# Transformer pair with a routed expert layer: scatter weights on GpSimd, another order on the SyncE queue, a tail transfer per tile

### What does this kernel compute?

```python
def _L1_ffn_ref(hidden_states, gate_w, w1, w2, sw1, sw2, sw3):
    x = hidden_states.reshape(-1, H)                       # 2048 x 512
    scores = softmax(einsum('th,eh->te', x, gate_w))
    topk_w, topk_idx = lax.top_k(scores, 2)                # two of eight experts
    topk_w = topk_w / (topk_w.sum(-1, keepdims=True) + 1e-20)
    cw = zeros((T, 8)).at[arange(T)[:, None], topk_idx].add(topk_w)
    def body(acc, ew):
        w1e, w2e, cwe = ew
        g, u = split(x @ w1e, 2, axis=-1)                  # 512 -> 2 x 352
        return acc + cwe[:, None] * (silu(g) * u @ w2e)
    moe = scan(body, zeros_like(x), (w1, w2, cw.T))
    shared = silu(x @ sw1.T) * (x @ sw2.T) @ sw3.T
    return moe + shared

x = x + _L0_xattn_ref(_layernorm(x), ctx)
x = x + _L0_ffn_ref(_layernorm(x), ...)
x = x + _L1_xattn_ref(_layernorm(x), ctx, ctx, ...)
x = x + _L1_ffn_ref(_layernorm(x), ...)
```

### Which lines change?

GpSimd itself computes the second weights, four tiles at a time, each as soon as the first scatters of these four tiles have landed. The four groups of scatters have a semaphore each. SyncE stores the result of groups 0 and 1 before it waits for the scatters, and GpSimd stores groups 2 and 3. Each tile's tail (2 words a row) is loaded right after the turn of its rows, on the same semaphore. Experts 2 and 3 are loaded by ScalarE's queue when the last up product of the shared expert is done, experts 4 and 5 by SyncE behind its first three turns, experts 6 and 7 by ScalarE in four pieces each. The places of the experts in SBUF change with it.

```diff
--- before.py
+++ after.py
@@ -243,7 +243,7 @@
             sem("a_" + n) for n in ("bias", "valid", "rowmax", "negmax", "rscale"))
         a_scores, a_masked, a_probs, a_probsT_psum, a_probsT, a_readout, a_rinv, a_resid = (
             sem("a_" + n, 1) for n in ("scores", "masked", "probs", "probsT_psum", "probsT", "readout", "rinv", "resid"))
-        out_stored = sem("out_stored")
+        out_stored, last_stored = sem("out_stored"), sem("last_stored")
         weights_loaded, c_hi, c_lo = sem("weights_loaded"), sem("c_hi"), sem("c_lo")
         c_gram = sem("c_gram")
         c_proj, c_copied = sem("c_proj"), sem("c_copied", 4)
@@ -273,7 +273,8 @@
         d_logits, d_route, d_exp, d_weights = (sem("d_" + n) for n in ("logits", "route", "exp", "weights"))
         d_place = sem("d_place")
         d_chosen, d_counts, d_slots, d_tile_expert = (sem("d_" + n) for n in ("chosen", "counts", "slots", "tile_expert"))
-        d_scattered = sem("d_scattered")
+        SG = 4
+        scattered = [sem(f"scattered{i}") for i in range(TILES // SG)]
         d_gate_ps, d_up_ps, d_silu = (sem("d_" + n) for n in ("gate_ps", "up_ps", "silu"))
         d_prod, d_hhi, d_hlo = sem("d_prod", 2), sem("d_hhi"), sem("d_hlo", 2)
         d_y_ps, d_acc = sem("d_y_ps", 2 * GT), sem("d_acc", GT)
@@ -281,7 +282,6 @@
         row_stored, row_turned = ([sem(f"row_{n}{i}") for i in range(2)] for n in ("stored", "turned"))
         t_thi, t_tlo = sem("t_thi"), sem("t_tlo", 1)
         x_loaded = [loads[2 + i] for i in range(XR)]
-        tail_loaded = loads[5]
         h_turned = [loads[6 + i] for i in range(2)]
         d_weighted = sem("d_weighted")
         t_y_added, t_y_left = [sem(f"t_y_added{h}") for h in range(2)], sem("t_y_left", YR)
@@ -289,7 +289,7 @@
         t_gu, t_silu, t_h = sem("t_gu"), sem("t_silu"), sem("t_h", 2)
 
         def x_turns(i):
-            return loaded_inputs(2) + 16 * (i // XR) + 16
+            return loaded_inputs(2) + 32 * (i // XR) + 32
 
         def h_turns(i):
             return loaded_inputs(6) + 16 * (i // 2) + 16
@@ -339,11 +339,20 @@
 
             return not isinstance(t, int) or 0 <= t < TILES
 
-        HOME = [5, 6, 0, 1, 2, 3, 4, 7]
+        HOME = [5, 6, 2, 3, 0, 1, 4, 7]
         RING_DONE = 16 * (FC // RAW)
 
-        def expert_weights(e):
-            return (experts[:, HOME[e], :].rearrange("p (k u) -> p k u", k=KC), split_w[e].rearrange("k p u -> p k u"))
+        def load_expert(engine, e, pieces, signal):
+            to = experts[:, HOME[e], :].rearrange("p (k s u) -> p s k u", k=KC, s=pieces)
+            weights = split_w[e].rearrange("k p (s u) -> p s k u", s=pieces)
+            for s in range(pieces):
+                engine.dma_start(to[:, s], weights[:, s]).then_inc(signal, 16)
+
+        def store_group(engine, m, signal):
+            for h, o in enumerate(outs):
+                columns = slice(h * DIM // len(outs), (h + 1) * DIM // len(outs))
+                engine.dma_start(o[0:TOK, :].rearrange("(t p) d -> p t d", p=P)[:, m * GT:(m + 1) * GT, :],
+                                 x_res[:, m * GT:(m + 1) * GT, columns]).then_inc(signal, 16)
 
         block = top.enter_context(nc.Block())
 
@@ -445,8 +454,8 @@
                 sp.dma_start(row_store[t * P:(t + 1) * P, :], parts).then_inc(row_stored[t % 2], 16)
 
             def load_part(e, k, s):
-                to, weights = expert_weights(e)
-                sp.dma_start(to[:, k, s * UNIT:(s + 1) * UNIT], weights[:, k, s * UNIT:(s + 1) * UNIT]).then_inc(loads[e], 16)
+                part = slice((2 * k + s) * UNIT, (2 * k + s + 1) * UNIT)
+                sp.dma_start(experts[:, HOME[e], part], split_w[e, k, :, s * UNIT:(s + 1) * UNIT]).then_inc(loads[e], 16)
 
             parts_left = [(e, k, s) for e in range(2) for k in range(KC) for s in range(2)]
             for s in range(-1, TILES + 2):
@@ -459,10 +468,16 @@
             for i in range(2):
                 sp.wait_ge(row_stored[i], 16 * (TILES // 2))
             sp.dma_start(xn_all[:, :, 0:DIM].bitcast(F16), row_store.rearrange("(t p) d -> p t d", p=P)).then_inc(d_filled, 16)
+            for m in range(GROUPS - 2):
+                sp.wait_ge(d_acc, done(d_acc, m * GT + GT - 1))
+                store_group(sp, m, out_stored)
+
             def turn_rows(i):
                 if i >= XR:
                     sp.wait_ge(t_gu, i - XR + 1)
-                sp.dma_start_transpose(xgT[:, i % XR], sorted_x[i * P:(i + 1) * P, 0:DIM].bitcast(F16)).then_inc(x_loaded[i % XR], 16)
+                rows = sorted_x[i * P:(i + 1) * P, :]
+                sp.dma_start_transpose(xgT[:, i % XR], rows[:, 0:DIM].bitcast(F16)).then_inc(x_loaded[i % XR], 16)
+                sp.dma_start(tail[:, i, :], rows[:, DIM:ROW]).then_inc(x_loaded[i % XR], 16)
 
             def turn_hidden(i):
                 sp.wait_ge(t_tlo, done(t_tlo, i))
@@ -470,17 +485,18 @@
                     sp.wait_ge(t_y, i - 1)
                 sp.dma_start_transpose(thT[:, i % 2], th_parts[:, i % 2].rearrange("p s c -> p (s c)")).then_inc(h_turned[i % 2], 16)
 
-            sp.wait_ge(d_scattered, 16 * TOP_K * TILES)
-            sp.dma_start(tail[:], sorted_x.rearrange("(i p) w -> p i w", p=P)[:, :, DIM:ROW]).then_inc(tail_loaded, 16)
+            for i in range(TILES // SG):
+                sp.wait_ge(scattered[i], 16 * SG * TOP_K)
             for i in range(XR):
                 turn_rows(i)
-            for e in (2, 3):
-                sp.dma_start(*expert_weights(e)).then_inc(e23_loaded, 16)
+            for e in (4, 5):
+                load_expert(sp, e, 1, e45_loaded)
             for i in range(SLOTS):
                 turn_hidden(i)
                 if i + XR < SLOTS:
                     turn_rows(i + XR)
-            sp.wait_ge(out_stored, 16 * GROUPS * len(outs))
+            sp.wait_ge(out_stored, 16 * (GROUPS - 2) * len(outs))
+            sp.wait_ge(last_stored, 16 * 2 * len(outs))
             for h in range(len(outs)):
                 sp.wait_ge(t_y_added[h], 16 * SLOTS)
 
@@ -570,27 +586,31 @@
             pool.wait_ge(d_filled, 48 + 16)
             pool.wait_ge(d_slots, 1)
             for c in range(TOP_K):
-                pool.wait_ge(d_weighted, c + 2)
                 for t in range(TILES):
                     at = c * TILES + t
+                    if c and t % SG == 0:
+                        pool.wait_ge(scattered[t // SG], 16 * SG)
+                        pool.tensor_scalar(xn_all[:, t:t + SG, WEIGHT].bitcast(F32),
+                                           slot_f32[:, TOP_K + c, t:t + SG].unsqueeze(2), 1.0 / WS, None,
+                                           ALU.mult).then_inc(d_weighted, 1)
+                    if t % SG == 0:
+                        pool.wait_ge(d_weighted, 2 + (t // SG + 1 if c else 0))
                     pool.indirect_dma_start(
                         sorted_x, bass.IndirectOffsetOnAxis(slot_u32[:, at:at + 1], 0), xn_all[:, t, :], None,
-                    ).then_inc(d_scattered, 16)
+                    ).then_inc(scattered[t // SG], 16)
 
             half = [slice(h * DIM // len(outs), (h + 1) * DIM // len(outs)) for h in range(len(outs))]
-            for m in range(GROUPS):
-                pool.wait_ge(d_acc, done(d_acc, m * GT + GT - 1))
-                if m == GROUPS - 1:
-                    pool.memset(th[:, HID:3 * P], 0.0).then_inc(filled, 1)
-                for h, o in enumerate(outs):
-                    pool.dma_start(o[0:TOK, :].rearrange("(t p) d -> p t d", p=P)[:, m * GT:(m + 1) * GT, :],
-                                   x_res[:, m * GT:(m + 1) * GT, half[h]]).then_inc(out_stored, 16)
-
-            for pair_loaded in (e23_loaded, e45_loaded, e67_loaded):
-                pool.wait_ge(pair_loaded, RING_DONE + 32)
+            pool.wait_ge(d_acc, done(d_acc, (GROUPS - 1) * GT - 1))
+            store_group(pool, GROUPS - 2, last_stored)
+            pool.wait_ge(d_acc, done(d_acc, TILES - 1))
+            pool.memset(th[:, HID:3 * P], 0.0).then_inc(filled, 1)
+            store_group(pool, GROUPS - 1, last_stored)
+
+            for pair_loaded, pieces in ((e23_loaded, 1), (e45_loaded, 1), (e67_loaded, 4)):
+                pool.wait_ge(pair_loaded, RING_DONE + 32 * pieces)
                 pool.sem_inc(experts_in_order, 1)
-            pool.wait_ge(out_stored, 16 * GROUPS * len(outs))
-            pool.wait_ge(tail_loaded, loaded_inputs(5) + 16)
+            pool.wait_ge(out_stored, 16 * (GROUPS - 2) * len(outs))
+            pool.wait_ge(last_stored, 16 * 2 * len(outs))
             for i in range(SLOTS):
                 pool.wait_ge(t_ycopy, done(t_ycopy, i))
                 for h, o in enumerate(outs):
@@ -1122,8 +1142,8 @@
                 hidden_silu(q)
                 hidden_high(q)
             act.wait_ge(d_up_ps, 3 * GROUPS)
-            for e in (4, 5):
-                act.dma_start(*expert_weights(e)).then_inc(e45_loaded, 16)
+            for e in (2, 3):
+                load_expert(act, e, 1, e23_loaded)
```

(21 more changed lines are left out.)

### What did one profiled run look like?

One profiled execution on the slowest core, in us unless ns is written; L12 is line 12 of the kernel. 1 busy time (PEld: TensorE's weight loads), 2 busy tenths in 40 slices (PEclk: granted clock), 3 DMA queues, 4 the chain that ended last, 5 costly groups with the idle time before them and its releaser, 6 DMA issues. The chain is left out here.

```text
span 926.6 us, 12792 instructions
## 1 busy us (share of the span) xinstructions
PE 823.8 (89%) x4175; PEld 437.5 (47%) x4175; DVE 488.5 (53%) x871; ACT 272.2 (29%) x438; POOL 282.6 (31%) x240
## 2 busy tenths in 40 slices
PE   4787777799999999999979998997976999999993
PEld 3455433244444444486634443543443555555551
DVE  4489679838777887553447887733220221112210
ACT  1222221224545545463102222311111332233321
POOL 1011043401001000000026773066112555555554
PEclk9989997899999999999999999998997999999998
DMA  9911013336987988678035787734999988899984
GB/s 305 364 39 64 34 69 106 69 140 195 270 249 234 247 235 251 207 239 296 1 108 116 175 193 177 250 150 189 260 397 254 131 134 131 130 132 131 136 118 59
DMA packets 190085, 161.78 MB, mean 175 GB/s; under 512 B 141264, under 2 KB 155344, under 8 KB 190032
## 3 DMA queue, kind: packets, MB, share of 16 engines
q1 hardware_dynamic: 172976, 129.31, 52.2%
q0 software_dynamic: 14944, 22.85, 12.3%
q10 hardware_dynamic: 2112, 8.91, 2.4%
HBM read 71.11 MB, written 57.35 MB: 139 GB/s over the span
## 5 line engine op out<-in xcount | busy, mean ns | idle before, releaser
L684 PE MATMUL bank<-xT,wq 128*128 128x512 f16 (+1 forms) x768 | 175.4, 383 | 2.6 <-DVE xT L1266 2.6
L601 POOL DMA_INDIRECT out<-xn,tail x78 | 121.1, 1553 | 117.7 <-ACT xn L1143 56.8
L903 PE MATMUL bank<-experts,xgT 128*128 x468 | 140.2, 313 | 2.5 <-DMA xgT<-sorted_x 2.1
L904 PE MATMUL bank<-experts,xgT 128*128 x468 | 140.2, 313 | 0.0
L684 PEld LDWEIGHTS bank<-xT,wq 128*128 128x128 f16 x768 | 75.7, 99 | 96.3 <-issue 4.5
L1625 DVE SCALAR_TENSOR_TENSOR th<-bank,tg 128x352 f32<-128x352 f32 x39 | 20.5, 524 | 152.0 <-ACT tg L1132 152.0
L921 PE MATMUL bank<-experts,thT 128*128 x351 | 84.1, 386 | 13.0 <-DMA thT<-th_parts 11.1
L502 POOL TENSOR_SCALAR vareps<-meanvar 128x2 f32<-128x2 f32 (+1 forms) x16 | 5.8, 361 | 291.5 <-DVE meanvar L1250 220.1
L697 PE MATMUL bank<-wq,fT_hi 128*128 128x512 f16 x192 | 76.2, 397 | 19.8 <-DVE fT_lo L1327 16.7
L697 PE MATMUL bank<-wq,fT_lo 128*128 128x512 f16 x192 | 76.3, 397 | 0.0
L848 PE MATMUL bank<-xT,sw_split 128*128 128x512 f16 (+1 forms) x288 | 65.5, 389 | 6.0 <-DVE hp L1498 6.0
(11 more groups left out here) (195 smaller groups left out, 1268.5 us busy)
## 6 DMA issues: line engine op xcount, KB each, us to landing
unit_f<-in_experts SPq DMA_DIRECT2D x36, 544.0 KB, 4.9
split_w<-unit_split SPq DMA_DIRECT2D x36, 544.0 KB, 3.7
sorted_x<-pad_row SPq DMA_DIRECT2D x3, 3341.0 KB, 25.3
raw<-in_ffn SPq DMA_DIRECT2D x12, 768.0 KB, 4.3
experts<-split_w ACTq DMA_DIRECT2D x4, 2176.0 KB, 23.4
experts<-split_w SPq DMA_DIRECT2D x16, 272.0 KB, 3.2
experts<-split_w SPq DMA_DIRECT2D x2, 2176.0 KB, 19.0
x_res<-in_x SPq DMA_DIRECT2D x8, 512.0 KB, 9.8
```

The costliest lines, as they stand in the source:

```text
L601: pool.indirect_dma_start(o, bass.IndirectOffsetOnAxis(tail[:, i, 0:1], 0), ty[:, i % YR, half[h]], None, compute_op=ALU.add,).then_inc(t_ ...
L684: last = pe.matmul(bank[at][:], wq[:, c, (t * KC + k) * P:(t * KC + k + 1) * P], part[:, k, bass.ds(g * GW, GW)], start=(k == 0 and part i ...
L903: pe.matmul(bank[2 * half][:, 0:HID], rows, experts[:, home, at:at + HID], start=first, stop=end)
L904: last = pe.matmul(bank[2 * half + 1][:, 0:HID], rows, experts[:, home, at + HID:at + 2 * HID], start=first, stop=end)
```

### What were the times without the change?

| what | value |
| --- | --- |
| time, median of 3 runs (lowest to highest) | 931.65 us (927.15 to 931.92) |
| the profiled execution: time, span | 928.38 us, 926.6 us |
| TensorE busy over the span | 823.8 us (89%) |
| VectorE / ScalarE / GpSimd busy | 488.5 / 272.2 / 282.6 us |
| granted TensorE clock, mean | 0.962 |
| share of the chain that ended last: turned rows awaited | 2% |
| one load of an expert (2176 KB) by ScalarE's queue, issue to landing | 23.4 us median |
| one load of an expert by SyncE's queue, issue to landing | 19.0 us median |
| the one transfer of all 39 tails, issue to landing | 8.9 us |

### What was expected?

TensorE was taken to set the pace, broken by two stalls; whether the first's 8.5 us survive was left to the second, expected to end likeliest 8 us earlier. Sum -8 us: 923.5 us, between 913 and 932.

### Did it help?

The kernel now needs 0.75% less time.

The changed kernel takes 923.0 us (median of 8 runs, 921.17 to 928.02) beside 930.94 us (8 runs, 927.15 to 933.52): ratio 0.9925, 95% interval 0.9899 to 0.9952. The profiled execution has a span of 919.4 us, 7.2 us less than before. Its last tile's matmuls end at 905.8 us; before they ended at 913.2 us, and not at 907, where the chain that ended last leaves TensorE.

The account below looks back on a forecast made before the run.

Parts of the forecast that it names:

- the stall in the shared expert: In the shared expert VectorE holds products back for scatters and second weights: TensorE idles 6.0 us, slow clock costs 2.5 us.
- The first term: In the shared expert, moving weights to GpSimd saves about 8.5 us; tiles can begin near 671 us instead of 679.
- The second term: In the first tiles, TensorE's wait for turned values ends 5 to 12 us earlier, likeliest 8.
- the second stall: In the first tiles turned hidden values are awaited 11.1 us, turned rows take 20.43 us to land, DMA engines being full.
- The stores: Two megabytes of stores go into the scatter, ahead of the first tiles: about 5 us at 400 GB/s.
- The tails: In every tile, tail loads (8.9 us for all 39) add 0.23 us to 5.5 us, DMA 0.92, so no loss.
- The small pieces: In the first tiles, experts 6 and 7 in small pieces may let turns through sooner; no separate size given.
- The way to slower: In SyncE's queue, experts 4 and 5 delay hidden turn 0 and row turn 3 to near 716 us; kernel 940 us.

### Why the time came out as predicted, and not quite by the sum predicted

**Main cause.** The change made the kernel 7.0 us faster by the ratio (0.9925 of 930.9 us is 923.9; the medians are 7.9 us apart) because the last of the six expert loads (13 MB in all, as they are issued at the start of the tiles) lands 7.8 us earlier: 92.0 us after the first scatter instead of 99.8. The turns that the first tiles need travel beside these loads. They are held up until the loads are through, and TensorE with them; after that a tile takes 5.52 us in every kernel. The loads are through earlier for two reasons, and both are needed. They start 7.5 us earlier, since the stall in the shared expert is gone and ScalarE reaches its loads sooner (with that stall put back they still started 3.0 us earlier than before, now with SyncE's). And SyncE has issued its first three turns of rows by then, with no stores and no transfer of all tails beside them or ahead of them, so that the loads still take 43 us and no more. One profiled execution of each kernel, in us after the first scatter:

| kernel | first expert load issued | last expert load landed | between | end | median time |
| --- | --- | --- | --- | --- | --- |
| changed | 49.3 | 92.0 | 42.7 | 313.5 | 923.0 |
| changed, experts 6 and 7 in two whole transfers | 49.0 | 91.1 | 42.1 | 315.0 | 924.4 |
| changed, but second weights on VectorE again | 53.8 | 96.5 | 42.7 | 318.1 | 926.2 |
| before | 56.8 | 99.8 | 43.0 | 319.9 | 930.9 |
| changed, but one transfer of all tails ahead of the turns | 49.4 | 101.9 | 52.5 | 323.5 | 929.2 |
| changed, but stores of groups 0 and 1 by GpSimd | 49.0 | 103.5 | 54.5 | 325.1 | 933.0 |
| before, with only the second weights on GpSimd | 49.0 | 112.1 | 63.1 | 335.4 | 939.7 |

Where all three turns are issued ahead of the first load, the loads take 42 to 43 us; where the load comes before the third turn (the last three rows), they take 52 to 63. The end comes 220 to 224 us after the last landing in all seven. (The kernel that issues the loads of experts 6 and 7 only after the third tile has another course and is told below.) The medians follow the same order but for one place, as a single execution can lie some us off its median (the last row's by 9 us).

The end of the shared expert does not set the time by itself. With only the second weights moved to GpSimd it came just as early as in the changed kernel (63.7 and 64.1 us after the first scatter), and the kernel took 939.7 us, in ratio 0.76% more than before (interval 0.44% to 1.08%): ScalarE's expert loads had come forward and met stores, tails and turns, and three turns took 51 us to issue in the profiled execution. With the weights put back on VectorE in the changed kernel the shared expert ended 9.1 us later, and the time was 926.2 us, 3 us more, with intervals that overlap. The parts do not add: undone one at a time, the weights, the tails and the stores cost 3, 6 and 10 us, and all together 8. What pays is that turns of rows come first and alone.

**The first term: 8.5 us from the stall in the shared expert.** The prediction took 6.0 us of waiting and 2.5 us of slow clock. Right in size: from the first scatter to the end of the shared expert it was 72.6 us and is 64.1, and TensorE, busy 17.22 of 22 us at 0.84 of its clock there, is busy all 22 at 1.00. As a contribution to the end it was worth 3 us by the run that put the weights back on VectorE, and worse than nothing alone.

**The second term, which is the whole of the predicted sum: the second stall, in the first tiles, ends 5 to 12 us earlier, likeliest 8.** Right: the second down product starts at 704.3 us instead of 711.8 (the row of before below), and from there both kernels run at 5.52 us a tile.

```profile
711.80 1.94 PE bank L921 x9
```

The prediction said that this stall ends when the bulk loads leave, and that is what the runs show: in six of the seven kernels of the table TensorE's first down product starts 0.3 to 0.8 us after the last expert load has landed. In the kernel before it started earlier, and TensorE then waited for turned rows, which landed 0.6 us after the last load. Right as well was that loads would start about 8 us earlier (7.5 us); that they would run against the first turns was not. With experts 6 and 7 loaded in two whole transfers TensorE's wait changed from 14.8 us for ScalarE's silu to 17.0 us for turned hidden values, and the time was the same (924.4 us, ratio 0.9928 beside 0.9925). With these two loads issued after the third tile, the first down product started 11.4 us earlier, 0.9 us after the last of the other four had landed.

**The stores.** The prediction priced their move at the 5 us in which 2 MB pass the DMA engines. Mis-sized: with the stores put back behind the scatters the kernel took 933.0 us, 10 us more (9 us by the ratios). The rest is what they do to the turns: these slip into ScalarE's loads, the third turn alone took 10.4 us to issue, and SyncE's own loads started 12.5 us later.

**The tails: the step that was left out.** The prediction counted them as a cost of 0.23 us a tile that does no harm. They did no harm: a tile takes 5.52 us in both kernels. What they cost the DMA engines the runs do not show. Their share from 780 to 890 us rose from 0.90 to 0.96, but it is 0.88 with the same tails where experts 6 and 7 are loaded in two whole transfers, and 0.93 with one transfer of all tails. What the prediction missed is a gain: one transfer of all tails stands ahead of the first turns, and with it put back the kernel took 929.2 us, 6 us more.

That the time came within 1 us of the forecast is in part luck: the prices of the stores and of the tails were too small, while the gains of the parts overlap (19 us one by one, 8 together), which the prediction did not work out.

**The small pieces.** The prediction hoped that experts 6 and 7 in pieces would let turns through sooner. No turn was waiting that they could have let through: ScalarE was held from 670.8 to 690.6 us by issuing eight pieces of 544 KB, where two whole loads took 1.02 us before, and its first silu and hence the first hidden turn came late. The packets of ScalarE's queue rose from 2112 to 5280 for the same 8.91 MB. That was no loss because the turns would have waited anyway: with two whole loads the first hidden turn was issued in time and landed only 21.7 us later. On this point the Trainium skill's page "DMA: Bandwidth & Descriptors", section "Issuing engines are not separate DMA queues", says that the time the sequencer needs to initiate a DMA is usually small relative to the DMA itself; here the measurement differs and decides: the third and fourth piece held ScalarE for 5.4 and 6.6 us and landed 18.4 and 14.5 us after their issue began, and the eight together held it for 20 us.

**The way to slower** that the prediction feared, hidden turn 0 stuck behind experts 4 and 5 in SyncE's queue, did not happen in the changed kernel: it was issued only at 692.9 us, 5 us before the last weights landed, and hidden turns landed 2.7 to 5.6 us after their issue. With two whole loads it did happen (21.7 us from issue to landing), but it ended near 699 us, not 716, and the kernel took 924.4 us, not 940: the loads were through by then.

**Turns against bulk.** While ScalarE's loads were in flight the first three turns landed after 15.4 us at the median (with one tail transfer ahead of them) where they land after 3.6 us alone. The same page, section "Queues, rings and completion order", says that a DMA engine goes round its queues packet by packet, which fits: SyncE's queue moved 0.57 MB of turns and tails in 2564 packets in the changed kernel between 650 and 656 us, while a whole expert load has far larger ones (8.91 MB in 2112 packets), and if these are the packets that the page means, each small one would give way to a large one. No run here isolates the order of single packets.

**What stays open.** How much is still to be had. Issuing the loads of experts 6 and 7 only after the third tile removed 11 us in front of the first down product and gave nothing (926.9 us). The late loads stopped TensorE a second time, so that its last matmuls ended only 2.7 us earlier; and GpSimd, which waits for all experts ahead of its first addition, started 4.2 us later, at 707.84 us, with the end 217 us after that. A kernel without that wait was not run. The change also swapped which experts go by ScalarE's queue and which by SyncE's, and no run undoes that alone. And the losses of 3 us are near what the runs can tell apart.

### What carries over to other kernels?

Before counting a removed stall as a gain, look at which DMA issues hang on the end of the stage it shortens: they come forward too, and may meet small, urgent transfers. Put the urgent chain (here the first turns) first and alone in its queue and on the engines, with stores ahead of it in time, tiny transfers behind it, and bulk loads last. And when an experiment removes a wait without moving the end, look for the next serial chain, here additions that start behind a wait for weights which the first tiles do not need, and look whether the wait has only moved, here to the third tile.

### What did the runs show of the hardware?

Issuing a DMA held its engine for much longer than a microsecond while bulk loads were in flight, and more so for a transfer cut into many packets: the eight pieces of experts 6 and 7 (5280 packets on ScalarE's queue) held ScalarE for 20 us in the changed kernel, and for 32 us (672.8 to 704.5) with the stores of groups 0 and 1 behind the scatters; the same bytes in two whole transfers (2112 packets on that queue) held it for 1.0 us. On SyncE a single turn took 14.2 us to issue beside bulk loads and 1.25 us on nearly idle DMA engines. A transfer of 39 KB in 8-byte rows took 4.6 us nearly alone, 8.9 us beside stores, and 29.0 us beside stores and expert loads.
